# Graph attention plus gated recurrence on eight cores: row logits and h kept in PSUM, small VectorE operations with one tensor input, shared weights rounded by ScalarE

**Trace summary.** The page is one execution under the profiler, slowest core; times in us unless marked ns, Lnnn a source line. Parts: engine busy times, 40 slices in busy tenths (PEclk is TensorE's granted clock), DMA queues, the critical chain, the costliest instruction groups (busy, mean ns, idle before and its releaser), DMA issues.

```text
span 130.0 us, 1759 instructions; the slowest of 8 cores (128.1 to 130.0 us)
## 1 busy us (share of the span) xinstructions
PE 114.2 (88%) x560; PEld 89.2 (69%) x560; DVE 80.4 (62%) x247; ACT 65.3 (50%) x136; POOL 61.4 (47%) x86
## 2 busy tenths in 40 slices
PE   6999566868898899999999999999999999999720
PEld 6977354647786667777777677776877668778610
DVE  1025999997829327972289722897228972289772
ACT  3018975659431638561385613856138561385331
POOL 3015889895836864087040860408603086040370
PEclk9999999999968999999999999999999999999975
DMA  4799894000000000000000000000000000000004
GB/s 53 191 316 305 297 369 151 0 0 0 3 0 0 3 5 0 0 0 3 0 0 0 0 5 0 0 0 0 0 0 0 5 0 0 0 0 0 0 0 161
DMA packets 2312, 6.07 MB, mean 47 GB/s; under 512 B 384, under 2 KB 896, under 8 KB 2304
## 3 DMA queue, kind: packets, MB, share of 16 engines
q1 hardware_dynamic: 2160, 5.84, 14.4%
q10 hardware_dynamic: 144, 0.13, 0.3%
HBM read 5.44 MB, written 0.52 MB: 46 GB/s over the span
## 4 chain that ended last, share of the span: by engine, by line
PE 55%; POOL 14%; DVE 14%; DMA 6%; issue 4%; ACT 3%; SPq 1%; DVEq 1%; POOLq 0%
PE bank L932 27%; DMA adj_in<-adj_turned 6%; PE bank L941 5%; PE bank L945 5%; PE bank L942 5%; POOL hs L328 4%; PE bank L981 4%; DVE hT L753 3%; POOL g_hi L334 3%; DVE bank L749 3%; POOL absent L288 2%; PE bank L973 2%; PE bank L969 2%; PE bank L968 2%; ACT bank L498 1%
## 5 line engine op out<-in xcount | busy, mean ns | idle before, releaser
L383 POOL TENSOR_TENSOR adj_in<-adj_in,hT 128x512 f32<-128x512 f32 x8 | 10.4, 1299 | 38.3 <-ACT adj_in L490 38.3
L932 PE MATMUL bank<-adjT,hN_hi 128*128 128x512 f32 x80 | 23.8, 413 | 1.4 <-ACT hN_hi L457 0.9
L932 PE MATMUL bank<-adjT,hN_lo 128*128 128x512 f32 x80 | 22.3, 403 | 0.0
L932 PEld LDWEIGHTS bank<-adjT,hN_hi 128*128 128x128 f32 x80 | 14.9, 193 | 4.7 <-issue 1.9
L932 PEld LDWEIGHTS bank<-adjT,hN_lo 128*128 128x128 f32 x80 | 14.7, 190 | 3.1
L730 DVE TENSOR_TENSOR m_lo<-bank,m_hi 128x512 fp32r<-128x512 f32 x10 | 6.9, 688 | 12.5 <-ACT m_hi L478 12.5
L884 PE MATMUL bank<-hs,prob 128*128 128x128 f32 x64 | 9.2, 286 | 5.9 <-POOL hs L328 5.8
L884 PEld LDWEIGHTS bank<-hs,prob 128*128 128x128 f32 x64 | 7.7, 191 | 9.0 <-POOL hs L328 9.0
L482 ACT ACTIVATE adj_in<-bank,bias 128x512 f32<-128x512 f32 x10 | 6.9, 690 | 11.9 <-PE bank L945 11.9
L941 PE MATMUL bank<-m_hi,gate_hi 128*128 128x512 f32 x30 | 12.8, 426 | 0.0
L945 PE MATMUL bank<-m_lo,gate_hi 128*128 128x512 f32 x30 | 11.8, 394 | 0.0
(11 more groups left out here) (130 smaller groups left out, 242.3 us busy)
## 6 DMA issues: line engine op xcount, KB each, us to landing
adj_in<-adj_turned SPq DMA_DIRECT2D x8, 512.0 KB, 10.7
xT<-x_turned SPq DMA_DIRECT2D x1, 512.0 KB, 5.9
gate_in<-gate_w SPq DMA_DIRECT2D x1, 512.0 KB, 13.2
out<-adj_in SPq DMA_DIRECT2D x1, 256.0 KB, 2.5
head_in<-head SPq DMA_DIRECT2D x1, 128.0 KB, 5.8
out<-adj_in ACTq DMA_DIRECT2D x1, 128.0 KB, 1.9
out<-adj_in SPq DMA_DIRECT2D x1, 128.0 KB, 1.8
head_in<-head SPq DMA_DIRECT2D x1, 65.0 KB, 1.9
```

Source lines behind the costliest of these rows:

```text
L383: pool.tensor_tensor(rest[u], rest[u], before(n)[u][:], ALU.mult).then_inc(rest_ready[u], 1)
L932: i = pe.matmul(bM[o][:], part[k][:, q, :], adjT[:, k * HT + q, cols(o)], start=(first and part is parts[0] and q == 0), stop=(last and pa ...
```

**Old kernel.**

| item | value |
|---|---|
| median of 3 runs (lowest to highest) | 131.82 us (131.67 to 132.79) |
| the profiled execution's own time | 131.88 us |
| its span on the slowest core (core 5) | 130.0 us |
| PE busy | 114.2 us, 88% |
| DVE busy | 80.4 us, 62% |
| ACT busy | 65.3 us, 50% |
| POOL busy | 61.4 us, 47% |
| first minimum of the logits (`nmax`, block 0) | 12.07 us from the span's start |

**Task.**

```python
# x (8, 1024, 128), adj (1024, 1024) of zeros and ones, float32
h = x @ others_weight
e[i, k] = u1[idx1] + u2[idx2]        # idx pairs come from a reshape: rows repeat
e = where(e >= 0, e, 0.1 * e)        # leaky
att = softmax(where(adj > 0, e, -9e15), axis=1)
x = layernorm(x + att @ h + x @ self_weight)
for step in range(5):                # gated unit, m = adj @ h twice (in = out)
    z = sigmoid(av @ w3.T + w3_b + h @ u3.T + u3_b)
    r = sigmoid(av @ w4.T + w4_b + h @ u3.T + u3_b)
    hv = tanh(av @ w5.T + w5_b + (r * h) @ u5.T + u5_b)
    h = (1 - z) * h + z * hv
x = layernorm(x + h)
```

**Modification.** The leaky row logits are written back to their PSUM bank and the logits read them there. The low part of the shared weights reads h from PSUM. Four small VectorE operations turn from forms with two tensor inputs into `tensor_scalar`, whose second operand is a column given as a scalar. `weigh_high` (the rounding of `g_hi`) goes from GpSimd to ScalarE. The first layer norm signals tile by tile, TensorE starts the first adjacency product by tile, and the eight `without_neighbours` products and `all_empty` are placed earlier.

```diff
@@ gpsimd
-                def weigh_high(t):
-                    pool.wait_ge(weight_ready, t + 1)
-                    pool.tensor_scalar(g_hi[:, t, :], h[:, t, :], weight[:, t:t + 1], 1.0, ALU.mult, ALU.mult)\
-                        .then_inc(g_hi_ready, 1)
                     scale_h(t)
-                    weigh_high(t)
@@ scalar
+                def weigh_high(t):
+                    act.wait_ge(weight_ready, t + 1)
+                    act.activation(g_hi[:, t, :], h[:, t, :], ACT.Identity, scale=weight[:, t:t + 1])\
+                       .then_inc(g_hi_ready, 1)
                 copy_row(1)
                 exponentials(1)
+                weigh_high(0)
                 round_high(3)
                 exponentials(2)
+                weigh_high(1)
                 copy_h(1)
                 round_high(4)
                 exponentials(3)
+                weigh_high(2)
                 for t in range(4, NT):
                     if t + 1 < NT:
                         round_high(t + 1)
                     exponentials(t)
+                    weigh_high(t - 1)
+                weigh_high(NT - 1)
@@ vector
-                    dve.scalar_tensor_tensor(out=row_logit[:, t, :], in0=s_row[:, t, :], scalar=ALPHA, in1=s_row[:, t, :],
+                    dve.scalar_tensor_tensor(out=bV[t][:], in0=s_row[:, t, :], scalar=ALPHA, in1=bV[t][:],
                                              op0=ALU.mult, op1=ALU.min).then_inc(row_logit_ready, 1)
-                    dve.tensor_tensor(nlogit[:, t, H:H + 1], c_absent[:, t:t + 1], own_logit[:, t % HT:t % HT + 1],
+                    dve.tensor_scalar(nlogit[:, t, H:H + 1], c_absent[:, t:t + 1], own_logit[:, t % HT:t % HT + 1], None,
-                    dve.tensor_tensor_reduce(nlogit[:, t, 0:H], row_logit[:, t // HT, :], absent[:, t, :],
+                    dve.tensor_tensor_reduce(nlogit[:, t, 0:H], bV[t // HT][:], absent[:, t, :],
-                    dve.scalar_tensor_tensor(out=extra[:, c], in0=deg[:, c], scalar=-1.0, in1=empty[:, c],
-                                             op0=ALU.add, op1=ALU.add).then_inc(extra_ready, 1)
+                    dve.tensor_scalar(extra[:, c], deg[:, c], -1.0, empty[:, c], ALU.add, ALU.add)\
+                       .then_inc(extra_ready, 1)
-                    dve.scalar_tensor_tensor(out=total[:, c], in0=prob[:, t, H:H + 1], scalar=extra[:, c],
-                                             in1=psum_[:, c], op0=ALU.mult, op1=ALU.add).then_inc(total_ready, 1)
+                    dve.tensor_scalar(total[:, c], prob[:, t, H:H + 1], extra[:, c], psum_[:, c], ALU.mult, ALU.add)\
+                       .then_inc(total_ready, 1)
-                    dve.tensor_tensor(weight[:, t:t + 1], prob[:, t, H:H + 1], rtotal[:, t:t + 1], ALU.mult)\
+                    dve.tensor_scalar(weight[:, t:t + 1], prob[:, t, H:H + 1], rtotal[:, t:t + 1], None, ALU.mult)\
-                    dve.scalar_tensor_tensor(out=g_lo[:, t, :], in0=h[:, t, :], scalar=weight[:, t:t + 1],
+                    dve.wait_ge(h_copied, t // HT + 1)
+                    dve.scalar_tensor_tensor(out=g_lo[:, t, :], in0=bH[t // HT][:, t % HT * D:t % HT * D + D],
+                                             scalar=weight[:, t:t + 1],
@@ vector, first_norm(0): all_empty now ahead of the VECTOR_ROUNDS copy, was behind first_norm(0)
+                        dve.wait_ge(all_empty_in_psum, 1)
+                        dve.tensor_scalar(all_empty[:], all_empty_psum, 1.0 / H, None, ALU.mult)\
+                           .then_inc(all_empty_ready, 1)
@@ tensor
                     elif t <= NT - late:
                         upper_rows(t - 1)
+                    if 1 <= t <= HT:
+                        without_neighbours(t - 1)
                 for t in range(NT - late, NT):
                     upper_rows(t)
-                for t in range(2):
+                for t in range(HT, NT):
                     without_neighbours(t)
@@ tensor, the first adjacency product
-                for p in range(2):
-                    if p == 0:
-                        pe.wait_ge(pool_low_ready, len(POOL_ROUNDS))
-                    else:
-                        pe.wait_ge(scalar_low_ready, len(FIRST_SCALAR_ROUNDS))
+                pe.wait_ge(pool_low_ready, len(POOL_ROUNDS))
+                for q in range(QT):
+                    pe.wait_ge(hN_hi_ready[0], q + 1)
                     for o in range(2):
-                        from_first(0, p, o)
-                    if p == 0:
-                        for t in range(2, NT):
-                            without_neighbours(t)
+                        adjacency(o, 0, (hN_hi,), range(q, q + 1), first=True)
+                pe.wait_ge(scalar_low_ready, len(FIRST_SCALAR_ROUNDS))
+                pe.wait_ge(first_hN_hi_ready[0], 1)
+                for o in range(2):
+                    adjacency(o, 0, (hN_hi,), range(QT, HT))
```

More of the change, by code:

```diff
@@ L74, in build_program @@
         s_row = sb("s_row", [P, 2, H])
-        row_logit = sb("row_logit", [P, 2, H])
         c_raw = sb("c_raw", [P, HT])
@@ L671, in turn_mean, with norm_first @@
                     dve.tensor_scalar(minus_mean[:, t], ymv[:, t, 0], -1.0, None, ALU.mult).then_inc(minus_mean_ready[u], 1)
-                def norm_first(u, dst, done, count):
+                def norm_first(u, dst, done):
                     for q in range(QT):
                         t = u * HT + q
-                        i = dve.tensor_scalar(dst(u, q), y0(t), ymv[:, t, 0:1], yrs[:, t:t + 1], ALU.subtract, ALU.mult)
-                    i.then_inc(done[u], count)
+                        dve.tensor_scalar(dst(u, q), y0(t), ymv[:, t, 0:1], yrs[:, t:t + 1], ALU.subtract, ALU.mult)\
+                           .then_inc(done[u], 1)
                 def first_low(u, p):
@@ L691, in first_norm @@
                     dve.wait_ge(yrs_ready[u], 1)
-                    norm_first(u, lambda u, q: hN_hi[u][:, q, :], hN_hi_ready, 2)
-                    norm_first(u, lambda u, q: x1[:, u * HT + q, :], x1_first_ready, 1)
+                    norm_first(u, lambda u, q: hN_hi[u][:, q, :], hN_hi_ready)
+                    norm_first(u, lambda u, q: x1[:, u * HT + q, :], x1_first_ready)
                     dve.wait_ge(hN_hi_ready[u], 2)
-                    dve.wait_ge(x1_first_ready[u], 1)
+                    dve.wait_ge(x1_first_ready[u], 2)
                     first_low(u, 0)
                     if u == 0:
+                        dve.wait_ge(all_empty_in_psum, 1)
+                        dve.tensor_scalar(all_empty[:], all_empty_psum, 1.0 / H, None, ALU.mult)\
+                           .then_inc(all_empty_ready, 1)
                         for t in VECTOR_ROUNDS:
@@ L704, in _ @@
                 first_norm(0)
-                dve.wait_ge(all_empty_in_psum, 1)
-                dve.tensor_scalar(all_empty[:], all_empty_psum, 1.0 / H, None, ALU.mult).then_inc(all_empty_ready, 1)
                 first_norm(1)
@@ L1003, in from_first @@
                 def from_first(n, p, o):
[L1005 to L1009, removed]
-                    else:
-                        pe.wait_ge(hN_hi_ready[0], 2 * n + p + 1)
+                    pe.wait_ge(hN_hi_ready[0], 2 * n + p + 1)
                     adjacency(o, 0, (hN_hi,), range(p * QT, p * QT + QT), first=True)
@@ L1028, in turn_input @@
                 def turn_input(u):
-                    pe.wait_ge(x1_first_ready[u], 1)
+                    pe.wait_ge(x1_first_ready[u], 2)
                     pe.wait_ge(x1_ready[u], 1)
@@ L1035, in _ @@
                 pe.wait_ge(deg_ready, NT)
-                for p in range(2):
-                    if p == 0:
-                        pe.wait_ge(pool_low_ready, len(POOL_ROUNDS))
-                    else:
-                        pe.wait_ge(scalar_low_ready, len(FIRST_SCALAR_ROUNDS))
-                    for o in range(2):
-                        from_first(0, p, o)
-                    if p == 0:
-                        for t in range(2, NT):
-                            without_neighbours(t)
+                pe.wait_ge(pool_low_ready, len(POOL_ROUNDS))
+                for q in range(QT):
+                    pe.wait_ge(hN_hi_ready[0], q + 1)
+                    for o in range(2):
+                        adjacency(o, 0, (hN_hi,), range(q, q + 1), first=True)
[3 more added lines that the diff above has]
+                    adjacency(o, 0, (hN_hi,), range(QT, HT))
                 turn_upper()
```

**Estimate beforehand.** The prediction took GpSimd and VectorE to bound each other in the attention stage. It summed 2.7 (last hs sooner) + 1.2 (products moved) + 0.2 (starting by tile) = 4.1 us, so 127.7 us, between 126.2 and 129.6.

**After the run.** The edit saved 3.3% of the run time.

The changed kernel takes 127.75 us (median of 4 runs, 127.37 to 128.43) against 132.03 us before (median of 4, 131.67 to 132.79). The ratio is 0.9674, with a 95% interval from 0.9613 to 0.9735: 3.3% faster. The profiled execution took 128.43 us, with a span of 126.6 us on core 5.

The account below looks back on a forecast made before the run.

Parts of the forecast that it names:

- VectorE and GpSimd took turns over their SBUF operands, and bounded the blocks together: Attention stage: GpSimd's 128x128 scaling, 0.41 us alone, takes 1.07 while VectorE forms logits from two SBUF inputs.
- about 0.4 us of VectorE's wait per block would go: Attention blocks of 2.17 us: with the colliding inputs taken away, VectorE loses about 0.4 us of waiting per block.
- ScalarE would become the new bound at 1.8 us a block, with VectorE near 1.75: Attention blocks: ScalarE, about 1.45 us a block, gains one 128x128 operation adding about 0.35, reaching 1.8; VectorE near 1.75.
- seven blocks would give back 2.5 us, and the last hs come 2.7 us sooner: Attention stage: seven blocks give about 0.35 us each, 2.5 us; GpSimd's last hs, at 30.18 us, comes some 2.7 sooner.
- taking g_hi off GpSimd shortens the blocks: Attention stage: the change moves g_hi off GpSimd, whose own list becomes shorter; no separate size was given for the blocks.
- the products moved out of the chain give 1.2 us, and starting by tile 0.2: TensorE, after attention: six products, 1.39 us, ahead of the adjacency product's second half move into idle time, 1.2; tiles 0.2.
- ScalarE could fill up and hold the norm back: First norm: late ScalarE rounding and table load, with costlier PSUM logits, would leave only the products' 1.2 us: 131.5 us.
- the gate steps are untouched: Gate steps, after the attention stage: no change there; all else from there on is a chain and shifts whole.

**Why the prediction was right, and which of its steps were not.**

The main cause of the gain is that VectorE's large operations of the attention stage no longer have two tensor inputs in SBUF. With the row logits and h read from PSUM, and nothing else changed, the kernel took 129.73 us against 131.74 on the same chip (ratio 0.9823), and the steady block fell from 2.21 to 1.81 us. With only this part taken out of the changed kernel, 0.8% of the gain of 3.3% was left (130.62 us, ratio 0.9920, where the changed kernel has 127.75 us and 0.9674), and the block rose from 1.89 to 2.30 us. The second cause is the order on TensorE: with only the `without_neighbours` products and `all_empty` placed earlier and the first norm and adjacency product taken tile by tile, the kernel took 130.48 us against 131.74, 1.1% less. A steady block is the time from the sixth to the seventh minimum of the logits.

- **That VectorE and GpSimd took turns over their SBUF operands, and bounded the blocks together.** Right. In the kernel before, GpSimd's scaling of 128x128 took 905 ns in the mean of the later blocks of core 5, and in the changed one 372. With the row logits and h of the changed kernel put back in SBUF, logits that took 0.74 us alone took 1.16 when GpSimd's 0.62 us operation began at the same moment. The Trainium skill, page SBUF — State Buffer, section "SBUF: two separate sides", says that a VectorE operation with two SBUF inputs and a GpSimd operation that reads SBUF exclude each other for the whole instruction; the traces agree in the main: where the small operations had two inputs, a total of 128x1 took 1.02 us beside a gate sum of 0.99 us, while the logits of 1.16 us had lost 0.42 of the 0.62 us.
- **That about 0.4 us of VectorE's wait per block would go.** The size was about right: the steady block fell by 0.32 us, from 2.21 to 1.89. But the new form of the small product is not what took its wait away there. With the large operands in PSUM alone and the product in its old form, it took 0.16 us in most blocks instead of up to 0.60, and the block was shortest, 1.81 us. Only in two places did the old form still wait (0.39 us in the sixth block, 0.92 us at the end beside the gate sum). Elsewhere the new small forms lengthen the block, since the two products and the extra take 0.21 instead of 0.15 to 0.16 us each, and the total 0.27 instead of 0.22.
- **That ScalarE would become the new bound at 1.8 us a block, with VectorE near 1.75.** This step failed: the bounds are the other way round. The chain of waits stays on VectorE, at 1.89 us. ScalarE's list, g_hi included, took 1.61 us from one exponential to the next where it had nothing to wait for (19.17 to 20.78 us on core 5, before the steady blocks), so its 1.8 was too high; g_hi takes 0.40 us but adds only about 0.3, as the next operation starts before it ends. In the steady blocks ScalarE looks filled (its waits are about 0.1 us each), yet with the small operations in their old forms it did the same list in 1.81 us, and before the last exponential, with no rounding to do, it idled 0.65 us while the block stayed at 1.89. VectorE near 1.75 was too low by 0.14 us, of which the longer small forms are 0.08 (1.81 against 1.89).
- **That seven blocks would give back 2.5 us, and the last hs come 2.7 us sooner.** Mis-sized in its terms and close in its sum: the blocks gave 1.99 us (15.48 to 13.49), not 2.5, since the first three had little to give (on core 5 they went from 1.86, 1.79 and 2.47 us to 1.75, 1.76 and 2.34), while the last one gave 0.68 (2.57 to 1.89). The end of the stage gave 0.91 where the forecast had left 0.2, and 0.63 of it came with the large operands in PSUM alone (4.17 to 3.54). Together 2.90.
- **That taking g_hi off GpSimd shortens the blocks.** Wrong as a reason: with the rounding of g_hi back on GpSimd and all else as changed, the steady block stayed at 1.89 us and the kernel took 128.33 us. The move is worth 0.34 us once, ahead of the gate sum and the last hs.
- **That the products moved out of the chain give 1.2 us, and starting by tile 0.2.** Together 0.99 us instead of 1.4 on cores at the full clock (6.41 to 5.42 us): TensorE now waits 0.35 us for ScalarE's norm before the second half of the adjacency product. The clock, which the forecast did not count, gave another 0.7 to 1.0 us on each of three cores that had run at 1.2 GHz for 3.4 us; over eight cores the stretch fell by 1.33 us.
- **That ScalarE could fill up and hold the norm back.** It came true and cost little. Its idle time of 2.17 us before the norm is gone, and it starts the norm at 32.57 us, about when the shift that it needs is there: GpSimd's 0.19 us operation for it begins at 32.34. In the changed kernel with the small operations in their old two-input forms the same list was late and cost 0.34 us (5.42 to 5.76).
- **That the gate steps are untouched.** Nearly: the first of them got 0.35 us longer, by one VectorE wait at its end. All four kernels with the PSUM operands have this wait, on every core (16.5 to 16.6 us from one new h to the next), and the three without them, the kernel before among them, have not (16.2). Why is open.

In sum the forecast of 4.1 us met 4.28 by a mechanism that it named, and that the sum came so close is in part luck: the blocks gave 0.5 us less than forecast and the end of the stage 0.7 more, the order 0.4 less at the full clock, and two things that the forecast had at nothing, the clock (0.34 us on the mean of the cores) and the longer gate step (-0.35), cancel.

What stays open: the timed differences of 0.5 us for g_hi and for the small forms lie inside the intervals of the runs; it is the stretches of the traces and the mean spans of all cores (125.69 and 125.70 against 125.41 us) that show them. The logits and the low part of the shared weights were moved to PSUM together, so what each of the two is worth was not measured. Why the clock fell on one core and not on the next, with the same work, was not tried, and neither was the cause of the wait in the first gate step; the PSUM operands bring one more wait instruction per block into VectorE's list, and no run separates the two.

**What to carry to other kernels.**

Where VectorE and GpSimd work side by side, look for GpSimd operations of one shape with two lengths (here 0.37 and 1.07 us) and for tiny VectorE operations that end with a GpSimd one. The cure that worked here is to give VectorE's large two-input operations one operand in PSUM, where it was to begin with; moving work to a third engine did less (0.34 us against 2.0 of 131.7). Give a small operation its one-input form only where it meets a long GpSimd operation (0.27 instead of 1.02 us there), since the form itself cost 0.05 us more elsewhere, and put tiny matmuls into TensorE's idle time, not ahead of the product that the chain needs.

**What was not expected of the hardware.**

- A 128x1 `tensor_scalar` with two column scalars takes 0.27 us, and the form with two tensor inputs 0.22; with one column scalar, 0.21 against 0.16 for a 128x1 product of two tensors. A `tensor_scalar` with constants alone takes 0.15.
- Such a one-input operation from SBUF was not held up by GpSimd at all: 0.27 us beside a gate sum of 1.00 us that ran for nearly as long as four of them.
- Three cores in eight fell to 1.2 GHz for about 3.4 us behind a wait of 0.57 us and a row of one-column products, at 0.7 to 1.0 us each, and none of 40 profiled cores did once the order was changed.
- Which of VectorE and GpSimd loses when their SBUF operands collide changed from core to core in one run of one kernel: GpSimd's scaling at 1.07 us on six cores, the logits at 1.10 us on the other two.
